# Low parts of the decoded weights on GpSimd, and the first block turned and split ahead of the second weight job

**Profile.** The page is one execution under the profiler, slowest core; times in us unless marked ns, Lnnn a source line. Parts: engine busy times, 40 slices in busy tenths (PEclk is TensorE's granted clock), DMA queues, the critical chain, the costliest instruction groups (busy, mean ns, idle before and its releaser), DMA issues.

```text
span 1050.2 us, 23390 instructions
## 1 busy us (share of the span) xinstructions
PE 1010.4 (96%) x9514; PEld 698.5 (67%) x9514; DVE 696.6 (66%) x1605; ACT 553.4 (53%) x1008; POOL 98.4 (9%) x337
## 2 busy tenths in 40 slices
PE   6999999999999899989999999999999989999998
PEld 4888888887887444348877774444444434588887
DVE  7986545657647678755778877889889851443333
ACT  6754442442343667753322226787887877633332
POOL 0000000000000336320000000121021111100000
PEclk9999999999999989999999999999999999999999
DMA  7000043043031363121000002121210100000000
GB/s 208 2 20 17 2 138 74 1 139 74 1 81 61 86 165 94 52 58 36 1 1 21 1 1 63 34 46 38 57 38 3 22 3 1 2 1 1 21 1 21
DMA packets 85283, 44.20 MB, mean 42 GB/s; under 512 B 48056, under 2 KB 85176, under 8 KB 85176
## 3 DMA queue, kind: packets, MB, share of 16 engines
q1 hardware_dynamic: 85176, 42.71, 15.7%
HBM read 25.63 MB, written 16.78 MB: 40 GB/s over the span
## 4 chain that ended last, share of the span: by engine, by line
PE 83%; DVE 8%; ACT 4%; issue 2%; DMA 2%; SPq 0%; POOL 0%; ACTq 0%; DVEq 0%; POOLq 0%
PE psum L1034 17%; PE psum L779 15%; PE psum L875 10%; PE psum L964 9%; PE psum L1053 8%; PE psum L794 8%; PE psum L903 7%; PE psum L899 3%; DVE attn_part_max L1571 3%; ACT attn_prob L1362 2%; PE psum L826 1%; PE psum L123 1%; PE psum L1009 1%; DMA qk_rows<-qkv_parts 1%; PE psum L976 1%
## 5 line engine op out<-in xcount | busy, mean ns | idle before, releaser
L1357 ACT ACTIVATE attn_prob<-psum 128x512 f32<-128x512 f32 (+3 forms) x508 | 236.6, 543 | 71.2 <-PE psum L875 69.2
L1571 DVE TENSOR_REDUCE attn_part_max<-psum 128x1 f32<-128x512 f32 x384 | 241.8, 684 | 31.7 <-PE psum L899 16.5
L779 PE MATMUL psum<-ffn_xt,all_w_hi 128*128 128x512 f32 x512 | 166.8, 407 | 0.0
L964 PE MATMUL psum<-attn_prob,attn_vals 128*32 128x512 f32 (+3 forms) x1280 | 146.0, 531 | 4.1 <-POOL attn_prob L693 3.6
L1574 DVE CUSTOM_DVE_ANT_0 attn_junk<-psum,attn_mask 128x128 bf16<-128x128 f32 (+3 forms) x256 | 116.1, 489 | 42.5 <-PE psum L903 25.8
L1398 ACT ACTIVATE ffn_act_out<-psum 128x512 f32<-128x512 f32 x64 | 38.3, 599 | 142.7 <-PE psum L1034 142.0
L1053 PE MATMUL psum<-all_w_hi,ffn_inner 128*128 128x256 f32 x512 | 103.3, 287 | 0.2
L779 PEld LDWEIGHTS psum<-ffn_xt,all_w_hi 128*128 128x128 f32 x512 | 92.3, 191 | 16.6
L779 PE MATMUL psum<-ffn_xt,all_w_lo 128*128 128x512 f32 x256 | 101.5, 396 | 0.0
L794 PE MATMUL psum<-all_w_hi,ffn_inner 128*128 128x256 f32 x512 | 100.7, 282 | 0.3 <-DVE all_x L1522 0.2
L693 POOL TENSOR_SCALAR_AFFINE_SELECT attn_prob<-attn_prob 128x128 f32<-128x128 f32 x256 | 72.7, 299 | 264.2 <-ACT attn_prob L1357 203.2
(11 more groups left out here) (166 smaller groups left out, 1640.5 us busy)
## 6 DMA issues: line engine op xcount, KB each, us to landing
qk_rows<-qkv_parts SPq DMA_DIRECT2D x16, 384.0 KB, 2.6
qk_rows<-qkv_parts SPq DMA_DIRECT2D x16, 256.0 KB, 3.0
attn_q_early<-qk_rows SPq DMA_DIRECT2D x8, 384.0 KB, 4.0
attn_k_early<-qk_rows SPq DMA_DIRECT2D x8, 384.0 KB, 4.0
attn_vals<-v_rows SPq DMA_DIRECT2D x48, 64.0 KB, 3.7
attn_q_more<-qk_rows SPq DMA_DIRECT2D x8, 384.0 KB, 3.5
attn_k_more<-qk_rows SPq DMA_DIRECT2D x7, 384.0 KB, 4.6
attn_k_late<-qk_rows SPq DMA_DIRECT2D x6, 384.0 KB, 3.6
```

The lines of the kernel that those rows point to most:

```text
L779: last = nc.tensor.matmul(psum[:, 2 * m + q % 2, :], w_part[a][:, 3 * g + m, pl, o:o + P], xt[:, b % 2, c, pl, :], start=(n == 0), stop=(n ...
L964: last = nc.tensor.matmul(psum[32 * hd:32 * hd + 32, O0, at:BT], vals[:, key_slot(r) * SUB + kb % SUB, VALUES_AT[hd]:VALUES_AT[hd] + 32], ...
L1357: nc.scalar.activation(prob[:, n % PRING, at:BT], psum[:, score_bank(n), at:BT], ACT.Exp).then_inc(s["exp"], 1)
L1571: nc.vector.tensor_reduce(to, psum[:, bank, :], AX.X, ALU.max).then_inc(s["max_read"], 1)
```

**Timings so far.**

- time, median of 3 runs: 1051.04 us (1050.92 to 1051.94)
- the profiled execution, and its span: 1051.94 us, 1050.2 us
- mean granted clock of TensorE: 0.997
- TensorE busy (PE), weight loads (PEld): 1010.4 us (96%), 698.5 us (67%)
- VectorE busy (DVE): 696.6 us (66%)
- ScalarE busy (ACT): 553.4 us (53%)
- GpSimd busy (POOL): 98.4 us (9%)
- chain that ended last: PE 83%, DVE 8%, ACT 4%, issue 2%, DMA 2%

**Reference program.**

```python
def dequant(W_packed, scales):
    idx = stack([W_packed & 15, W_packed >> 4 & 15])   # two codes per byte
    return LUT[idx] * scales                           # per block of 32

def ffn(x):                       # x: [2048, 256], Wg, Wu: [2048, 256], Wd: [256, 2048]
    gate, up = x @ Wg.T, x @ Wu.T
    return (gelu_tanh(gate) * up) @ Wd.T

x = x + 0.5 * ffn(layernorm(x))
x = x + attention(layernorm(x))   # 16 heads of 16, causal
x = x + 0.5 * ffn(layernorm(x))
```

**Patch.** GpSimd's list gets `first_low` for jobs 0 and 1 and `weight_low` for jobs 1 to 11; VectorE keeps `weight_low(0)` alone. TensorE turns the first block of rows (`turn(0)`) ahead of the codes and scales of job 1, ScalarE and VectorE take it (`split(0)`) ahead of the work of job 1, and in slice 0 TensorE turns the scales of job 2 behind both `gate_up` instead of between them. The two functions are the same as before on another engine, but for one more wait in `weight_low`.

```diff
@@ gpsimd
+                        def first_low(n):
+                            pool.wait_ge(s["first_w_hi"], n + 1)
+                            nc.gpsimd.tensor_tensor(w_lo[:, n, :, 0:P], weight[:, n, :, 0:P], as_f32(w_hi[:, n, :, 0:P]),
+                                                    ALU.subtract).then_inc(s["first_w_lo"], 1)
+
+                        def weight_low(n):
+                            pool.wait_ge(s["w_hi"], n + 1)
+                            pool.wait_ge(s["w_lo"], n)
+                            cols = slice(P if n < 2 else 0, GT * P)
+                            nc.gpsimd.tensor_tensor(w_lo[:, n, :, cols], weight[:, n % 2, :, cols], as_f32(w_hi[:, n, :, cols]),
+                                                    ALU.subtract).then_inc(s["w_lo"], 1)
+
+                        first_low(0)
+                        first_low(1)
+                        for n in range(1, JOBS):
+                            weight_low(n)
@@ tensor
-                        for n in range(2):
-                            turn_codes(n)
-                            turn_scales(n)
+                        turn_codes(0)
+                        turn_scales(0)
                         turn(0)
+                        turn_codes(1)
+                        turn_scales(1)
...
                                 gate_up(b, q, 0)
-                                if n is not None:
+                                if n is not None and q:
                                     turn_scales(n)
...
                                 gate_up(b, q, 1)
+                                if n is not None and not q:
+                                    turn_scales(n)
@@ scalar
                         widen(1)
+                        split(0)
+                        first_high(0)
                         take_turned(1)
-                        first_high(0)
-                        split(0)
-                        first_high(1)
                         take_byte(2)
                         widen(2)
+                        first_high(1)
@@ vector
                         first_scale(0)
+                        split(0)
                         decode(1)
                         first_scale(1)
-                        split(0)
-                        first_low(0)
-                        first_low(1)
                         scale_weight(0)
                         scale_weight(1)
                         weight_low(0)
-                        weight_low(1)
...
                                     decode(n)
-                                if b == 0 and q - 1 in JOB_OF:
-                                    weight_low(JOB_OF[q - 1])
```

More of the change, by code:

```diff
@@ L1455, in first_scale @@
                                                            ALU.mult, ALU.mult).then_inc(s["first_weight"], 1)
[L1457 to L1461, removed]
                         def weight_low(n):
```

**Predicted.** TensorE, full from 27 us, was taken as the bound, so only its earlier idle time could be won: 1051.04 - 0.9 = 1050.1 us, 8 times in 10 between 1049.2 and 1051.4, with 0.90 on within 0.2%.

**After the run.** Change in run time: +0.62%.

The changed kernel took 1057.54 us (1056.74 to 1058.51, 4 runs) against 1051.35 us (1050.92 to 1051.94, 4 runs) for the kernel before: a ratio of 1.0062, 95% interval 1.0050 to 1.0073, so some 6 us lost. The two profiled executions took 1051.94 us (span 1050.2) and 1057.29 us (span 1055.5).

What follows compares the result with a forecast made beforehand.

Steps and rivals of the forecast that it cites:

- From 27 us on TensorE is full and a lighter VectorE buys nothing: 27 to 55 us: TensorE busy 28.00 of 28 us, VectorE 26.31; taking 1.22 us a job off VectorE gains nothing.
- GpSimd needs 2.38 us against 1.22, and this hides: Low parts of 128x1024: slower on GpSimd than VectorE, but hidden, since jobs come every 5 us.
- The two might slow each other, 1 to 2 us lost: Rival: low parts at 4 us, TensorE waits at slices 1 and 4; 1052.5 us; slower by over 0.2%: 0.06.
- The first gate matmul starts near 14.1 us: First block: turning rows about 1.0 us earlier starts this matmul near 14.1 us instead of 15.06.
- TensorE's wait of 0.81 us before the scales of job 4 goes, since VectorE scales job 3 about 1 us earlier: Before 27 us: without the 1.22 us low part ahead of it, VectorE's scaling comes earlier and TensorE's wait vanishes.
- The shift of 0.8 to 1.0 us is carried to the end: After the filling: TensorE runs full 0.8 to 1.0 us earlier, and the whole kernel ends 0.9 us earlier.

**Why the prediction was wrong.**

The main cause: while GpSimd subtracts one SBUF tile from another, VectorE cannot run an instruction that reads two tiles from SBUF, nor its 16-bit shift (held once, 1.76 us in place of 0.29), and the other way round (GpSimd took 3.44 us in place of 2.48 behind a VectorE subtraction). The second to start waits for the first to end. Each of GpSimd's eleven large subtractions (ten of some 2.49 us, one of 1.85) therefore held one VectorE instruction for 1.5 to 2.1 us, 21.5 us in all, where 13.9 us of low parts had been taken off VectorE. VectorE paces the decoding, so a slice with a job went from 5.0 to 5.97 us, TensorE waited, and the twelve `gate_up` matmuls that had begun at 86.50 us began at 93.18, 6.7 us later. With the large low parts put back on VectorE and all else kept, the kernel took 1050.72 us, ratio 0.9999 (0.9990 to 1.0008). With that kernel and an extra GpSimd subtraction for each job whose result nothing uses, it took 1069.44 us.

The Trainium skill states this on the page "SBUF — State Buffer", section "Who interferes with whom": a VectorE instruction with two SBUF inputs contends with a GpSimd instruction that reads SBUF, and the one that comes second fully blocks. The trace agrees: a join (VectorE's 128x1024 16-bit instruction that puts magnitude and sign of the codes together), 0.69 us by itself, lasted 2.79 us beside a subtraction of 2.51 us. The page adds that a GpSimd instruction that only writes does not block it, and that VectorE's two-port modes contend with GpSimd; it counts `tensor_scalar`, which the 16-bit shift is, among the instructions that can enter such a mode. With GpSimd's extra subtraction turned into a memset, which only writes, the join kept its 0.69 us and a shift of 0.29 us was held to 1.98 us. Both agree with the page; that the shift ran in such a mode is not shown here.

Point by point:

- **From 27 us on TensorE is full and a lighter VectorE buys nothing.** True of the kernel before, but read one way only. VectorE was busy 26.31 of those 28 us, so it had no room to lose a microsecond a slice. TensorE went from 28.00 to 24.28 us busy. That a lighter VectorE buys nothing was right: with each large low part on GpSimd cut in four pieces VectorE was busy 24.46 of the 28 us and TensorE 28.00, and the time was no better than before (1052.21 us).
- **GpSimd needs 2.38 us against 1.22, and this hides.** GpSimd's own duration was nearly right (2.49 us), and no engine waited for a large low part. The same subtraction in four pieces takes 3.84 us in place of 2.5, and yet that kernel took 1052.21 us. The step that failed is the price put on the move: it counted what GpSimd takes for its work, not what it takes from VectorE meanwhile.
- **The two might slow each other, 1 to 2 us lost.** The rival was right that the two engines hinder each other, and mis-sized. At its 1052.5 us it would even have counted as within 0.2%; all that was slower by more had a chance of 0.06. I had GpSimd slowed to 4 us and TensorE waiting at slices 1 and 4. It was VectorE that was held, once in each of eleven jobs, and the loss was 6.2 us.
- **The first gate matmul starts near 14.1 us.** It did, at 14.14.
- **TensorE's wait of 0.81 us before the scales of job 4 goes, since VectorE scales job 3 about 1 us earlier.** This failed. VectorE was done with that scaling at 29.07 us in place of 26.71, behind a held join, and the wait grew to 2.08 us. With the large low parts back on VectorE it was done at 27.37, and the wait was 1.12 us.
- **The shift of 0.8 to 1.0 us is carried to the end.** This failed too. The start of TensorE was not what set the moment from which it runs full; VectorE's chain of decoding and scaling was, and the new order put job 1 behind the first block there. With the large low parts on VectorE and the new order kept, TensorE was full from 27.52 us in place of 26.85, and the time did not change.

The loss shrinks on the way. In the two profiled executions the last product of the first feed-forward layer starts 6.8 us apart (342.1 against 335.3 us), the first of the second layer 5.3 us apart (481.2 against 475.9). The clock of TensorE accounts for most of that. In the attention between them TensorE comes out of the same wait of 2.90 us in both. The kernel before then has a granted clock of 0.50 (1.2 GHz) until about 375 us, some 6.6 us long, the changed kernel only from about 376.5 to 380. The distance is 6.85 us at the first matmul behind that wait and 5.68 at the same eight matmuls of 377.23 and 382.91 us, so 1.2 of the 1.5 us:

```profile
368.42 0.62 PE L903 MATMUL psum<-attn_k_early,attn_q_more 96*32 96x512 bf16 x4 [2.90 <-DVE attn_part_max L1571]
375.27 0.40 PE L920 MATMUL psum<-attn_k_early,attn_q_more 96*32 96x512 bf16 x4 [2.90 <-DVE attn_part_max L1585]
...
377.23 0.86 PE psum L964 x8
...
382.91 0.86 PE psum L981 x8
```

That is nothing that the change was meant to do, and whether it is so in every execution is not shown. It also stays open whether the new order adds to the loss. The low parts on GpSimd in the old order took 1056.07 us, 1.0043 (1.0027 to 1.0060), against 1.0062 (1.0050 to 1.0073) for the whole change.

**What to carry to other kernels.**

Before moving elementwise work from VectorE to GpSimd, list what VectorE runs meanwhile: each instruction with two SBUF inputs, and each 16-bit shift like the one here, can be held for the whole length of a GpSimd subtraction, so the move costs VectorE up to its GpSimd duration, not zero. If the work has to be there, cut it short, since VectorE got its turn between two GpSimd instructions: in four pieces it cost some 1 us (interval 0 to 2) in place of 6. And an engine's earlier start is worth something only if it, and not another engine's chain, sets when the steady state begins.

**What the runs showed of the hardware that was not expected.**

- A VectorE instruction that takes one of its two inputs from PSUM was not held. The split of the first block (L1519, `xt` from PSUM and SBUF) lay over a GpSimd subtraction of 12.78 to 13.51 us and kept its 1.23 us:

```profile
12.42 1.23 DVE L1519 TENSOR_TENSOR ffn_xt<-psum,ffn_xt 128x1024 fp32r<-128x1024 f32 x1 [1.14 <-ACT ffn_xt L1249]
...
12.78 0.73 POOL L670 TENSOR_TENSOR all_w_lo<-decode_weight,all_w_hi 128x256 fp32r<-128x256 f32 x1 [9.61 <-ACT all_w_hi L1232]
```

  With the large low parts in four pieces, the scaling of the weights, which takes the scales from PSUM, began at 26.81 us inside GpSimd's pieces of 24.35 to 28.18 and kept its 1.21 us.

- Held time counts as busy. VectorE's share rose from 66 to 67% while it had less to do, and no wait of VectorE names GpSimd. The signs are the means of the held groups, for the joins 1919 ns in place of 692, and "issue" in the chain.
- A stall can be paid twice, and not always. With the low parts in four pieces, and with a memset in each job in place of the subtraction, TensorE came out of a wait of 2.10 and of 2.82 us at 1.2 GHz and stayed there for some 3 and 6 us (granted clock 0.50 and 0.51). With the low parts on GpSimd in the old order it came out of a wait of 2.07 us at 2.4 GHz and fell to 1.2 about a microsecond later (granted clock 0.63 from 28.4 to 33.0 us). In the changed kernel it came out of waits of 2.00 and 2.08 us and stayed at 2.4 GHz (1.00).
- Starts that lie very close do not tell who is held. With a memset of 128x2048 in each job on GpSimd, a shift recorded 0.03 us ahead of a memset was held (1.98 us in place of 0.29, the memset 1.81). Another, recorded 0.02 us ahead of the next memset, kept its 0.29 us, and the memset took 2.00 us.
